# Tile-to-tile moves, another order of the ramp, and feed-forward weights prepared in slots 31 to 35, in a one-core vision tower

## The chip, the cores and the metric

One core of one Trainium2 chip runs the whole program; the other cores are idle. The metric is the device time of one execution in microseconds (us), and the kernel before is given as the median of three executions. Engines: TensorE (PE; PEld is its weight load), VectorE (DVE), ScalarE (ACT), GpSimd (POOL) and SyncE (SP), which here only issues transfers (DMAs).

## The reference, cut to what matters

Sixteen images of 256 x 256 pixels pass through three stages.

```
tokens:     3-level Haar split of the image into (h, v, d) bands and a rest
            w_l = softmax(flat(bands of level l) @ Wd_l + bd_l)      l = 1, 2, 3
            g   = sigmoid(flat(rest) @ Wa + ba)
            h   = Haar merge of the bands, each times its w_l, and the rest times g
attention:  n = layernorm(h); q, k, v = n @ W* + b*; 16 heads of 16, 256 tokens
            chunks of 64 tokens look at their neighbours; softmax; h += probs @ v
feed-fwd:   n = layernorm(h); u = fp8(relu(n @ w1.T + b1))
            h += fp16-like round(u @ fp8(w2).T + b2)
```

## The kernel before, in words

**Slots.** The order of all work is written out by hand. Every engine runs the same loop over slots -45 to 171 (`run_slots`), and in each slot it issues, in the order of its function's lines, the steps whose slot number fits. A step of image i stands in slot 8 i + OFF[name] (line 46), so an image starts every 8 slots; a step of a pair of images (the wavelet stage) in slot 16 k + TOFF[name] (line 54). The slots hold no time: an engine goes on as soon as the semaphores it waits for allow, but its own instructions never change order.

**Pairs: the token stage.** Two images are split, gated and merged together. For pair 0 the split and the merge run on DVE, for the others on POOL (`wavelet`, line 296). Between them DVE multiplies the bands with the token weights (`dot0` to `dots_3`, lines 822 to 847), PE adds the partial sums over partitions (`sums`, line 999), DVE and ACT make the gates (`logits`, `expo`, `gates`), and ACT scales the bands (`scale_deep`, `scale_1_0` to `scale_1_2`). The merge leaves the two images in the tile `merged`, with eight tokens of an image in one partition.

**Images: the front.** The layer norm needs one token in one partition. So SP stores `merged` in DRAM (four DMAs a pair, line 437) and, when they have landed, loads each image back in the other layout (two DMAs an image, lines 467 and 468). Then come `ln1_stats` (DVE), `ln1_rstd` (POOL), `ln1_norm` (DVE), `tr1` (PE transposes), `n1_out` (ACT copies the high half in fp16, DVE the rest), the products `qt` and `kt` (PE, line 901, 14 matmuls each), `q_out` and `k_out` (ACT and DVE again, into `parts_q` and `parts_k`) and `v`, `v_out`. The steps of the front are moved by `FRONT_SHIFT` for single images: image 1 comes 6 slots early, image 3 comes 4.

**The stacks.** For the scores each head needs its rows of q and k on top of each other in 64 partitions, with 16 further rows that hold masks and the place of the running maximum. SP puts the parts of q and k into DRAM in that order (three DMAs each, line 451), waits for them, and gets the finished stack with one DMA each of 512 KB (line 460). The 16 further rows are in DRAM from the start (lines 413 to 423).

**Scores.** In slots 10 to 17 of an image PE makes the scores by query (`sa`, line 912), one pair of heads (a duo) a slot, and DVE takes their maximum (line 759). There is one PSUM tile for it, so PE waits in each slot for DVE's maximum of the slot before. In slots 23 to 30 come the scores by key (`sb`, line 920), the exponentials on ACT (line 604), `pv` and `tb`. In slots 34 to 51 follow the residual, the second layer norm and the feed-forward part.

**Weights.** The attention weights (group 0) and the first feed-forward weights (group 1) are brought to a common scale and split in two fp16 halves: `max` (DVE, line 664), `sum` (PE, line 1007), `scale` (DVE), the high half (ACT, line 641), `split` (the low half, DVE, line 708). Group 0 stands in slots -20 to -9, group 1 in slots 1 to 6; the feed-forward products that need it start in slot 43.

```
for n, group in enumerate(W_GROUPS):
    for when, step in (("max", weights_max), ("scale", weights_scale), ("split", weights_lo)):
        if slot == group[when]:
            step(n, *group["matrices"])
```

**Queues.** SP issues all DMAs in one order, slot by slot, and waits there for what each needs: in a slot first `row` (the maxima of an image, which the scores by key need), then `h_store`, the puts, the gets, `load_h`, `store` of a finished image, `x_load` of a pair's pixels. POOL has `ln1_rstd`, `ln2_rstd`, `row`, `res`, `out_add` and then the wavelet steps of a slot.

Of the kernel before, what the change touches and what calls it, by code (L numbers as in the profile page):

```python
# [8 lines left out]
F32 = mybir.dt.float32  # L9
BF16 = mybir.dt.bfloat16  # L10
FP16 = mybir.dt.float16
# [34 lines left out]
OFF = dict(load_h=-7, ln1_stats=-5, ln1_rstd=-4, ln1_norm=-2, tr1=-1, n1_out=0, qt=1, q_out=2, kt=2, k_out=3, put_q=3, put_k=4,  # L46
           get_q=5, get_k=6, v=7, v_out=8, sa=10, top=18, mt=20, row=20, sb=23, pv=25, tb=26, half0=29, half1=33, res=34,
           ln2_stats=36, ln2_rstd=37, ln2_norm=39, tr2=40, n2_out=41, up0=43, up1=44, up2=45, up3=46, relu0=44, relu1=45,
           relu2=46, relu3=47, down=48, mlp=49, out_add=50, store=51)
FRONT = ("load_h", "ln1_stats", "ln1_rstd", "ln1_norm", "tr1", "n1_out", "qt", "q_out", "kt", "k_out", "put_q", "put_k",  # L50
         "get_q", "get_k", "v", "v_out")
FRONT_SHIFT = {1: -6, 3: -4}
# [3 lines left out]
            scale_1_2=-13, merge_3=-15, merge_2=-14, merge_lo=-13, merge_hi=-12, merge_even=-11, merge_odd=-10, h_store=-9)  # L56
DOT_SHIFT = {1: 3}
# [44 lines left out]

def pair_at(slot, name):
    for k in range(PAIRS):
        if slot == TOFF[name] + 16 * k + (DOT_SHIFT.get(k, 0) if name in ("dot0", "dot1", "dot2") else 0):
            return k
    return None
# [15 lines left out]
def build(nc, x, wqkv, w1, w2, wtok, small, rows, consts, bf16_ones, out):  # L123
    h_dram = nc.dram_tensor("h_dram", [IMAGES, TOK, E], F32, kind="Internal").ap()
    qk_dram = nc.dram_tensor("qk_dram", [2, STACK_BUFS, 2, ROWS, DUOS, TOK], FP16, kind="Internal").ap()
    rows_dram = nc.dram_tensor("rows_dram", [1, 2, ROWS - MAX_ROW, TOK], FP16, kind="Internal").ap()
    fixed_dram = nc.dram_tensor("fixed_dram", [2, ROWS - MAX_ROW, DUOS, TOK], FP16, kind="Internal").ap()

    with ExitStack() as ctx:
# [135 lines left out]
        h_stored = sem("h_stored")  # L265
        h_in = [sem(f"h_in{k}") for k in range(2)]
        put_done = [[sem(f"put_{t}{k}") for k in range(2)] for t in "qk"]
# [28 lines left out]
        def wavelet(engine, TT, slot, early, TS=None, STT=None):  # L296
# [87 lines left out]
            if (k := pair_at(slot, "merge_even")) is not None and mine(k, EARLY_MERGES):  # L384
                if k:
                    engine.wait_ge(h_stored, 64 * k)
                merge_cols(low[:], high[:], merged, ALU.add, 0)
# [4 lines left out]
        with nc.Block() as block:  # L392

            @block.sync
            def _(sp):
# [3 lines left out]
                def first_loads():  # L399
# [11 lines left out]
                    for at in (0, W):  # L411
# [4 lines left out]
                    sp.dma_start(fixed_dram.rearrange("a r j t -> (a r) j t"),  # L416
                                 rows_dram.rearrange("o a r t -> (o a r) t").unsqueeze(1).to_broadcast(
                                     [2 * (ROWS - MAX_ROW), DUOS, TOK])).then_inc(fixed_put, 16)
                    sp.wait_ge(fixed_put, 32)
                    for t in range(2):  # L420
                        dst = qk_dram[t, :, :, MAX_ROW:].rearrange("k g r j t -> (k g) (r j t)")
                        src = fixed_dram[t].rearrange("r j t -> (r j t)").unsqueeze(0).to_broadcast(dst.shape)
                        sp.dma_start(dst, src).then_inc(fixed_in, 16)

                def body(slot):
# [5 lines left out]
                    if (k := pair_at(slot, "h_store")) is not None:  # L431
                        sp.wait_ge(S["merged"], k + 1)
                        for n in range(2):
                            for s in range(2):
                                rows_of = h_dram[2 * k + n, :, s * P:(s + 1) * P]
                                at = n * W + s * 32
                                sp.dma_start(rows_of.rearrange("(b j) c -> b j c", j=8),
                                             merged[at:at + 32, :, :]).then_inc(h_stored, 16)

                    for t, name in enumerate("qk"):  # L440
                        if (i := image_at(slot, f"put_{name}")) is not None:
                            if i >= STACK_BUFS:
                                sp.wait_ge(got[t][i % 2], 16 * ((i - STACK_BUFS) // 2 + 1))
                            if i == 0:
                                sp.wait_ge(fixed_in, 32)
# [8 lines left out]
                    for t, name in enumerate("qk"):  # L454
                        if (i := image_at(slot, f"get_{name}")) is not None:
                            sp.wait_ge(put_done[t][i % 2], 48 * (i // 2 + 1))
                            if i >= STACK_BUFS:
                                sp.wait_ge(S["sb_done"], DUOS * (i - STACK_BUFS + 1))
                            src = qk_dram[t, i % STACK_BUFS].rearrange("g r j t -> (g r) j t")
                            sp.dma_start(stack[t][:, i % STACK_BUFS], src).then_inc(got[t][i % 2], 16)  # L460

# [680 lines left out]
```

## Time and profile before

| | us |
|---|---|
| three executions | 485.52, 479.24, 482.78 |
| median | 482.78 |
| profiled execution | 481.76 |
| its span, first to last instruction | 480.0 |
| busy: PE, DVE, ACT, POOL | 389.6, 327.3, 263.8, 218.9 |
| granted clock of TensorE, mean | 0.937 of full speed |

The span is what the rows below divide up; 1.76 us of the profiled execution lie outside it. A busy share is an average over a ramp of some 150 us, a steady part in which an image follows every 23 us or so, and a tail.

### The profile page before, as it was taken

The numbers are of one execution on the slowest core, as the hardware profiler recorded it, in microseconds if no ns is written. First come the engines' busy times: TensorE is split into PE (matmuls) and PEld (weight loads), VectorE is DVE, ScalarE is ACT, GpSimd is POOL, SyncE is SP. The second block draws the span as 40 slices with busy tenths as digits, with TensorE's granted clock in tenths as the row PEclk, the third lists the DMA queues.
The fourth block names the chain that finished last, engine by engine and source line by source line (L and its number), as shares of the span: only waits on it lengthen the run. The fifth ranks groups of instructions, "written<-read, shape, count | busy, mean of one in ns | idle before, by whom it ended". The sixth has DMA issues, their size and how long they took to land.

```text
span 480.0 us, 12219 instructions
## 1 busy us (share of the span) xinstructions
PE 389.6 (81%) x4533; PEld 250.8 (52%) x4533; DVE 327.3 (68%) x854; ACT 263.8 (55%) x500; POOL 218.9 (46%) x389
## 2 busy tenths in 40 slices
PE   0003834889878999999899999999999998998874
PEld 0001512344444666666667666767666665655663
DVE  6898578477796778887987788767666655542230
ACT  1012412225744777487748766876667575767643
POOL 9877682492484258526851643172302101022030
PEclk9999965577978999999999999999999998999998
DMA  8550590284262427243524252426333251000011
GB/s 309 240 170 6 154 278 7 76 231 127 73 180 56 139 63 210 78 144 100 166 80 145 57 166 81 144 67 178 93 109 98 88 146 39 11 23 1 25 37 30
DMA packets 52157, 53.13 MB, mean 111 GB/s; under 512 B 4465, under 2 KB 46065, under 8 KB 51825
## 3 DMA queue, kind: packets, MB, share of 16 engines
q1 hardware_dynamic: 52098, 52.34, 36.1%
q8 instruction: 37, 0.61, 0.5%
q14 instruction: 22, 0.18, 0.1%
HBM read 31.20 MB, written 22.17 MB: 111 GB/s over the span
## 4 chain that ended last, share of the span: by engine, by line
PE 49%; issue 23%; DVE 17%; DVEq 3%; POOL 3%; DMA 2%; SPq 2%; ACT 0%; POOLq 0%
PE ps_g L901 22%; PE ps_h L929 6%; PE ps_a L912 5%; PE ps_b L920 4%; PE ps_g L1056 3%; DVE tops L759 3%; DVE dot_junk L831 3%; PE ps_g L898 3%; PE ps_t L937 3%; PE ps_g L1027 2%; DVE n L818 2%; POOL w_sb L549 1%; POOL rstd L518 1%; DMA h<-h_dram 1%; DVE w_sb L818 1%
## 5 line engine op out<-in xcount | busy, mean ns | idle before, releaser
L759 DVE TENSOR_REDUCE tops<-ps_a 128x10 f32<-128x640 f32 x128 | 105.2, 822 | 64.7 <-PE ps_a L912 62.9
L604 ACT ACTIVATE probs<-ps_b,exp_scale 128x768 f32<-128x768 f32 x128 | 115.2, 900 | 15.1 <-PE ps_b L920 14.9
L901 PE MATMUL ps_g<-wqkv_sb,w 128*128 128x256 f16 x768 | 95.1, 275 | 2.8 <-DVE wqkv_sb L770 2.8
L593 ACT ACTIVATE wqkv_sb<-ps_g,small_sb,w_scales 128x256 fp8e4<-128x256 f32 x128 | 65.3, 560 | 34.5 <-PE ps_g L901 34.1
L901 PEld LDWEIGHTS ps_g<-wqkv_sb,w 128*128 128x128 f16 x768 | 71.9, 99 | 22.0 <-issue 8.8
L544 POOL TENSOR_TENSOR w_raw<-w_raw,h 128x512 f32<-128x512 f32 x16 | 20.3, 1269 | 105.5 <-DVE w_raw L794 105.4
L901 PE MATMUL ps_g<-n1t,wqkv 128*128 128x256 f16 x384 | 58.8, 294 | 0.0
L912 PE MATMUL ps_a<-stack_k,stack_q 48*64 48x128 f16 (+1 forms) x1024 | 45.4, 255 | 15.1 <-DVE tops L759 15.0
L929 PE MATMUL ps_h<-probs,vals 128*32 128x192 f32 x1024 | 57.2, 343 | 0.3 <-DVE logit L852 0.2
L920 PE MATMUL ps_b<-stack_q,stack_k 53*128 53x192 f16 x512 | 44.2, 252 | 1.6 <-ACT probs L604 1.6
L912 PEld LDWEIGHTS ps_a<-stack_k,stack_q 48*64 48x64 f16 x1024 | 19.4, 109 | 43.9 <-issue 23.1
L901 PEld LDWEIGHTS ps_g<-n1t,wqkv 128*128 128x128 f16 x384 | 34.4, 103 | 13.6 <-issue 2.4
L746 DVE TENSOR_TENSOR wqkv_sb<-ps_g,b 128x512 f16<-128x512 f32 x16 | 11.1, 692 | 37.8 <-PE ps_g L1056 37.8
L929 PEld LDWEIGHTS ps_h<-probs,vals 128*32 128x32 f32 x1024 | 27.6, 111 | 15.5 <-issue 10.7
L1056 PE MATMUL ps_g<-w_q,wqkv_sb 128*128 128x256 fp8e4 x256 | 30.6, 272 | 5.9 <-DVE vals L738 3.6
L901 PE MATMUL ps_g<-wqkv,n1t 128*128 128x256 f16 x192 | 27.3, 300 | 7.8 <-DVE vals L738 7.8
L937 PE MATMUL ps_t<-consts_sb,heads_t 128*128 128x128 f32 x128 | 28.4, 304 | 3.4 <-DVE w_raw L794 2.8
L564 ACT ACTIVATE expo<-logit 128x10 f32<-128x10 f32 x8 | 1.7, 212 | 50.9 <-DVEq L862 50.9
L1056 PEld LDWEIGHTS ps_g<-w_q,wqkv_sb 128*128 128x128 fp8e4 x256 | 24.3, 97 | 10.2 <-issue 4.5
L901 PEld LDWEIGHTS ps_g<-wqkv,n1t 128*128 128x128 f16 x192 | 19.2, 106 | 16.2 <-DVE vals L738 8.1
L831 DVE CUSTOM_DVE_ANT_0 dot_junk<-det,wtok_sb 128x768 f32<-128x768 f32 x24 | 26.6, 1120 | 0.8 <-issue 0.8
L622 ACT ACTIVATE heads_t<-ps_h 128x256 f32<-128x256 f32 x64 | 24.7, 386 | 2.0 <-PE ps_h L929 2.0
(139 smaller groups left out, 610.0 us busy)
## 6 DMA issues: line engine op xcount, KB each, us to landing
stack_q<-qk_dram SPq DMA_DIRECT2D x16, 512.0 KB, 3.8
stack_k<-qk_dram SPq DMA_DIRECT2D x16, 512.0 KB, 4.8
qk_dram<-parts_q SPq DMA_DIRECT2D x48, 128.0 KB, 1.9
qk_dram<-parts_k SPq DMA_DIRECT2D x48, 128.0 KB, 2.0
xb<-x SPq DMA_DIRECT2D x8, 512.0 KB, 3.6
h_dram<-merged SPq DMA_DIRECT2D x32, 128.0 KB, 2.7
h<-h_dram SPq DMA_DIRECT2D x32, 128.0 KB, 3.0
out<-w_sb SPq DMA_DIRECT2D x16, 128.0 KB, 1.9
```

The lines of the kernel that those rows point to most:

```text
L544: nc.gpsimd.tensor_tensor(h2[:, i % H2_BUFS], att[:], h[:, i % H_BUFS], ALU.add).then_inc(S["h2_ready"], 1)
L593: last = nc.scalar.activation(hid_q[:, f, :], general(f"up{n}")[:, (f % 2) * TOK:(f % 2 + 1) * TOK], ACT.Relu, bias=b1[:, f:f + 1], scale= ...
L604: nc.scalar.activation(probs[:, j % 4], ps_b[:, :, 0:2 * SPAN], ACT.Exp, scale=exp_scale[:, 0:1]).then_inc(S["exp_done"], 1)
L622: nc.scalar.activation(heads_t[:, g % 2, :], ps_h[:, 0:TOK], copy).then_inc(S["heads_t_ready"], 1)
L759: V.tensor_reduce(tops[:, i % 2, j::DUOS, 1:6], ps_a[:, :, 0:5 * W].rearrange("p g (c t) -> p g c t", c=5), AX_X, ALU.max).then_inc(S["max ...
L831: V.tensor_tensor_reduce(dot_junk[:, o * DA + D1:o * DA + D2], det[:, D1:D2], wtok_sb[:, o * DA + D1:o * DA + D2], 1.0, 0.0, ALU.mult, ALU ...
L901: last = mm(dst, weights(a, k), tokens(b, k), start=(bias is None and n == 0 and k == 0), stop=(n == len(HI_LO) - 1 and k == 1))
L912: last = mm(ps_a[at:at + W, g, block_ * P:block_ * P + width], q, k, start=True, stop=True)
L920: last = mm(ps_b[:, g, b * SPAN:(b + 1) * SPAN], k, q, start=True, stop=True)
L929: last = mm(ps_h[at:at + VS, b * W:b * W + SPAN], vals[:, i % VAL_BUFS, b, g * DUOS + j, :], probs[:, j % 4, g, b * SPAN:(b + 1) * SPAN], ...
L937: last = nc.tensor.transpose(dst[:, b], heads_t[:, quarter % 2, b * P:(b + 1) * P], ident)
L1056: last = mm(g[:, b * E:(b + 1) * E], hid_q[:, f, b * P:(b + 1) * P], w2_q[:, f, :], start=(f == 0), stop=(f == HID // P - 1))
```

## The change

- **Moves.** `merged` goes straight into `h`, with six DMAs an image (`move_tokens`), and the parts of q and k straight into the stacks, with six DMAs each. The DRAM tensors between them, the gets and `load_h` are gone. The 16 further rows are written into the stacks once, by four DMAs that broadcast from DRAM. `move_0` stands where `h_store` stood, `move_1` four slots later.
- **Order of the ramp.** Group 0 of the weights moves to slots -10, -9, -9 and -2. The dots, sums and gates of pair 1 move from slots -9 to -1 to slots -9 to 1, behind the first statistics. `ghost_floor` moves from slot 5 to 9.
- **Feed-forward weights.** Group 1 moves from slots 1, 3, 3, 6 to slots 31, 34, 34, 35.
- **Fronts.** Image 1 comes 1 slot early in place of 6, image 2 comes 2 slots late, image 3 comes 2 early in place of 4.

```diff
-FRONT_SHIFT = {1: -6, 3: -4}
+FRONT_SHIFT = {1: -1, 2: 2, 3: -2}
-            scale_1_2=-13, merge_3=-15, ..., merge_even=-11, merge_odd=-10, h_store=-9)
-DOT_SHIFT = {1: 3}
+            scale_1_2=-13, merge_3=-15, ..., merge_even=-11, merge_odd=-10, move_0=-9, move_1=-5)
+
+RAMP = {0: dict(move_1=-8),
+        1: dict(dot0=-9, dot1=-4, dot2=-2, dots_2=-1, dots_3=-1, sums=0, logits=0, expo=1, gates=1, scale_deep=1, scale_1_0=2,
+                scale_1_1=2, scale_1_2=2, move_0=7, move_1=8)}
-W_GROUPS = (dict(max=-20, sum=-17, scale=-10, split=-9, matrices=(0, 3)),
-            dict(max=1, sum=3, scale=3, split=6, matrices=(3, 4)))
+W_GROUPS = (dict(max=-10, sum=-9, scale=-9, split=-2, matrices=(0, 3)),
+            dict(max=31, sum=34, scale=34, split=35, matrices=(3, 4)))
-FLOOR_SLOT = 5
+FLOOR_SLOT = 9
...
+                    for t in range(2):
+                        for g in range(2):
+                            at = g * ROWS + MAX_ROW
+                            dst = stack[t][at:at + ROWS - MAX_ROW].rearrange("r k j t -> r (k j) t")
+                            src = rows_dram[0, t].unsqueeze(1).to_broadcast([ROWS - MAX_ROW, STACK_BUFS * DUOS, TOK])
+                            sp.dma_start(dst, src).then_inc(fixed_in, 16)
+
+                def move_tokens(i):
+                    k, n = divmod(i, 2)
+                    if i == 2 * k:
+                        sp.wait_ge(S["merged"], k + 1)
+                    if i >= H_BUFS:
+                        sp.wait_ge(S["h2_ready"], i - H_BUFS + 1)
+                    for s in range(2):
+                        at = n * W + s * 32
+                        for to, b, of, count in ((0, 0, 0, 16), (W, 1, 16, 8), (0, 1, 24, 8)):
+                            sp.dma_start(h[to:to + 8 * count, i % H_BUFS, b, s * P:(s + 1) * P],
+                                         merged[at + of:at + of + count]).then_inc(h_in[n], 16)
...
                             for part, ready in ((0, f"{name}_hi"), (1, f"{name}_lo")):
                                 sp.wait_ge(S[ready], i + 1)
                                 for of, block_ in (Q_BLOCKS, K_BLOCKS)[t]:
-                                    if of == part:
-                                        dst = qk_dram[t, i % STACK_BUFS, :, block_ * HD:(block_ + 1) * HD]
-                                        sp.dma_start(dst.rearrange("g d j t -> (d j) g t"),
-                                                     parts[t][:, part]).then_inc(put_done[t][i % 2], 16)
+                                    for g in range(2):
+                                        if of == part:
+                                            at = g * ROWS + block_ * HD
+                                            sp.dma_start(stack[t][at:at + HD, i % STACK_BUFS],
+                                                         parts[t][:, part, g]).then_inc(got[t][i % 2], 16)
...
+                        if slot > W_GROUPS[1]["sum"]:
+                            pe.wait_ge(S["w_scale_in"], 2)
```

The last wait stands ahead of `pv`; `sums` has the same one in place of its wait for pair 2. The waits for landed moves count 96 (six DMAs of 16) where they counted 16, 32, 48 or 64.

## Rows read from the trace of the kernel before

**Rows 1.** The page's 40 slices of 12 us: PE's busy tenths, its granted clock.
```profile
PE   0003834889878999999899999999999998998874
PEclk9999965577978999999999999999999998999998
```
**Rows 2.** Stages: length, busy us and count of PE, PEld, DVE, ACT, POOL; clock, DMA share, GB/s.
```profile
84.00:103.00 19.00, 16.63 (x113) 8.22 (x111) 10.26 (x18) 4.17 (x9) 11.46 (x20) 0.53 0.40 116
103.00:126.00 23.00, 18.81 (x249) 10.09 (x246) 18.44 (x55) 13.73 (x28) 8.80 (x24) 0.85 0.46 137
126.00:150.00 24.00, 19.77 (x220) 10.39 (x219) 19.18 (x40) 12.73 (x23) 18.15 (x27) 0.79 0.46 133
195.00:219.00 24.00, 24.00 (x313) 15.77 (x312) 19.72 (x61) 17.41 (x36) 8.82 (x25) 1.00 0.35 104
```
**Rows 3.** Timeline of the first 30 us: start, length, engine, line, operation, idle before.
```profile
13.41 0.57 PE L999 MATMUL ps_h<-dots,consts_sb 128*128 128x10 f32 x2 [13.41 <-DVEq L847]
13.53 1.74 DVE L664 TENSOR_REDUCE w_abs<-wqkv_sb 128x3 f32<-128x1536 f32 x1
15.95 0.17 DVE L852 TENSOR_TENSOR logit<-ps_h,consts_sb 128x10 f32<-128x10 f32 x1 [0.19 <-issue]
```
**Rows 4.** Timeline of the DMA queue: an issue's start and length.
```profile
27.78 2.62 SPq L437 DMA_DIRECT2D h_dram<-merged  x4
32.24 0.63 SPq L467 DMA_DIRECT2D h<-h_dram  x1
...
128.08 1.43 SPq L451 DMA_DIRECT2D qk_dram<-parts_q  x3
```
**Rows 5.** Timeline of POOL: first and last operation of two pairs' splits, the first rstd.
```profile
13.71 1.04 POOL L307 TENSOR_TENSOR low_in<-xb 128x512 f32<-128x512 f32 x1 [1.25 <-DMA xb<-x]
20.57 0.32 POOL L304 TENSOR_TENSOR det<-high_in 128x64 f32<-128x64 f32 x1
29.77 1.04 POOL L307 TENSOR_TENSOR low_in<-xb 128x512 f32<-128x512 f32 x1 [2.59 <-DMA xb<-x]
40.69 0.25 POOL L516 TENSOR_TENSOR var_eps<-mean_var,eps 128x2 f32<-128x2 f32 x1
```
**Rows 6.** Timeline of the DVE and ACT steps that the new order strings together.
```profile
32.50 3.01 DVE L708 SCALAR_TENSOR_TENSOR wqkv<-wqkv_sb,w_scales,wqkv 128x512 f16<-128x512 f32 x3
35.67 1.24 DVE L831 CUSTOM_DVE_ANT_0 dot_junk<-det,wtok_sb 128x768 f32<-128x768 f32 x1 [0.16 <-issue]
45.21 1.42 ACT L629 ACTIVATE det<-det,gate 128x16 f32<-128x16 f32 x6 [0.60 <-DVEq L878]
```
**Rows 7.** Timeline of PE: products at the low and the full clock, the first scores.
```profile
46.02 0.39 PE L898 MATMUL ps_g<-picks,bias 64*128 64x256 f16 x1 [2.04 <-DVE n1t L765]
52.08 0.83 PE L901 MATMUL ps_g<-n1t,wqkv 128*128 128x256 f16 x6
67.02 2.74 PE L901 MATMUL ps_g<-wqkv,n1t 128*128 128x256 f16 x12 [7.80 <-DVE vals L738]
69.69 0.48 PE L912 MATMUL ps_a<-stack_k,stack_q 48*64 48x128 f16 x8
89.40 1.46 PE L901 MATMUL ps_g<-n1t,wqkv 128*128 128x256 f16 x6
102.83 0.34 PE L920 MATMUL ps_b<-stack_q,stack_k 53*128 53x192 f16 x4
119.96 0.34 PE L920 MATMUL ps_b<-stack_q,stack_k 53*128 53x192 f16 x4
```
**Rows 8.** Timeline: the three long steps of the feed-forward weights.
```profile
46.53 2.28 DVE L664 TENSOR_REDUCE w_abs<-w_sb 128x1 f32<-128x2048 f32 x1
58.43 1.99 ACT L641 ACTIVATE w<-w_sb,w_scales 128x2048 f16<-128x2048 f32 x1
61.77 3.11 DVE L708 SCALAR_TENSOR_TENSOR w<-w_sb,w_scales,w 128x2048 f16<-128x2048 f32 x1
```
**Rows 9.** Timeline of DVE: the maximum of the fourth image's scores in slot 36.
```profile
132.86 0.79 DVE L759 TENSOR_REDUCE tops<-ps_a 128x10 f32<-128x640 f32 x1
```

More of the change, by code:

```diff
@@ L100, in quarter_at, with pair_slot, sums_before @@
     return (i, g) if not rest and 0 <= i < IMAGES else None
+def pair_slot(name, k):
+    return RAMP.get(k, {}).get(name, TOFF[name] + 16 * k)
 def pair_at(slot, name):
[L104 to L107, printed above, removed]
+    return next((k for k in range(PAIRS) if pair_slot(name, k) == slot), None)
+def sums_before(slot):
+    return sum(pair_slot("sums", k) < slot for k in range(PAIRS))
 def issued(slot, name, per=1):
@@ L264, in build @@
         x_in = [sem(f"x_in{k}") for k in range(2)]
-        h_stored = sem("h_stored")
         h_in = [sem(f"h_in{k}") for k in range(2)]
-        put_done = [[sem(f"put_{t}{k}") for k in range(2)] for t in "qk"]
         got = [[sem(f"got_{t}{k}") for k in range(2)] for t in "qk"]
@@ L385, in wavelet @@
                 if k:
-                    engine.wait_ge(h_stored, 64 * k)
+                    for n in range(2):
+                        engine.wait_ge(h_in[n], 96 * k)
                 merge_cols(low[:], high[:], merged, ALU.add, 0)
@@ L429, in body @@
                         sp.dma_start(dst, neg_row[:]).then_inc(row_in[i % 2], 16)
[L431 to L438, printed above, removed]
+                    for n in range(2):
+                        if (k := pair_at(slot, f"move_{n}")) is not None:
+                            move_tokens(2 * k + n)
                     for t, name in enumerate("qk"):
@@ L442, in body @@
                             if i >= STACK_BUFS:
-                                sp.wait_ge(got[t][i % 2], 16 * ((i - STACK_BUFS) // 2 + 1))
+                                sp.wait_ge(S["sb_done"], DUOS * (i - STACK_BUFS + 1))
                             if i == 0:
-                                sp.wait_ge(fixed_in, 32)
+                                sp.wait_ge(fixed_in, 64)
                             for part, ready in ((0, f"{name}_hi"), (1, f"{name}_lo")):
@@ L483, in _ @@
                 run_slots(body)
-                sp.wait_ge(h_stored, 64 * PAIRS)
                 for k in range(2):
@@ L801, in body @@
                             if count is None:
-                                dve.wait_ge(h_in[i % 2], 32 * (i // 2 + 1))
+                                dve.wait_ge(h_in[i % 2], 96 * (i // 2 + 1))
                             else:
@@ L967, in body @@
                             pe.wait_ge(S["row_ready"], n)
-                        if (n := sum(TOFF["sums"] + 16 * k < slot for k in range(PAIRS))):
+                        if (n := sums_before(slot)):
                             pe.wait_ge(S["logits_in"], n)
+                        if slot > W_GROUPS[1]["sum"]:
+                            pe.wait_ge(S["w_scale_in"], 2)
                         attend(i, g)
@@ L979, in body @@
                             pe.wait_ge(S["heads_t_ready"], quarters)
-                        if (n := sum(TOFF["sums"] + 16 * k < slot for k in range(PAIRS))):
+                        if (n := sums_before(slot)):
                             pe.wait_ge(S["logits_in"], n)
@@ L991, in body @@
                             pe.wait_ge(S["w_ready"], 1)
-                        if k == 2:
+                        if slot > W_GROUPS[1]["sum"]:
                             pe.wait_ge(S["w_scale_in"], 2)
@@ L1004, in body @@
                                 pe.wait_ge(S["w_ready"], 1)
-                            if (m := sum(TOFF["sums"] + 16 * k < slot for k in range(PAIRS))):
+                            if (m := sums_before(slot)):
                                 pe.wait_ge(S["logits_in"], m)
+                            if (m := issued(slot, "mt")):
+                                pe.wait_ge(S["row_ready"], m)
+                            if quarters:
+                                pe.wait_ge(S["heads_t_ready"], quarters)
                             mm(w_sum_ps, ones[:], w_abs[:], start=True, stop=True).then_inc(S["w_sum_done"], 1)
```

37 lines of the change are left out of this document (6 added, 31 removed).

## The prediction

> **What bounds the kernel now.** I read the page's slices first. PE is empty for the first three slices and full from the thirteenth to the thirty-seventh, and its granted clock sags in slices 7 to 12 [rows 1]. The table by stages says the same in numbers: from 195 to 219 us PE is busy 24.00 of 24.00 us at full clock, so there an image costs what PE's list costs, and nothing that SP, POOL or DVE does sooner is worth anything. Between 84 and 150 us PE is neither full nor at full clock: 0.53, 0.85 and 0.79, busy 16.6 of 19, 18.8 of 23 and 19.8 of 24, with DVE at 18.4 of 23 and 19.2 of 24 in the last two [rows 2]. So the time is ramp plus a steady part that is fixed, and whatever the ramp gains or loses up to about 150 us is carried whole to the end. I follow four marks through the ramp: the first product of image 0 (46.02), the first scores (69.69), the first scores by key of image 0 (102.83) and of image 1 (119.96) [rows 7].
>
> **Step 1, up to the first product: +0.5 us.** Group 0's maximum (1.74) leaves its place between the first dots and the logits. PE had the sums at 13.98, DVE read them at 15.95 [rows 3]; without it DVE reads at about 14.1, and `merged` is ready 1.8 earlier, at 26.0 in place of 27.8. Four stores took 2.62, 0.65 each, and the loads could start 1.84 after the last issue [rows 4]. Six moves at 0.65 and the same landing give the first image at 31.7. Before, its loads only began to be issued at 32.24, so some 4 us are gained here.
>
> They are not kept. In POOL's order the first `rstd` still stands behind pair 2's column and row splits, and it started there at 40.69, right behind them [rows 5]. These splits take 7.2 us undisturbed (13.71 to 20.89) and took 10.8 beside DVE's weight split and dots (29.77 to 40.6) [rows 5]. POOL was free 2.59 earlier, at 27.2, and waited for the pixels. Their load is issued behind the DMAs of the fixed rows, which change from DRAM copies to four broadcasts into 16 partitions; no row prices those. The pixels land between 27.2 and 29.8; I take 28.0, as SP reaches that load about a microsecond sooner. The splits I put at 8.9: DVE has two dots of 1.24 [rows 6] beside them, not the weight split. So POOL is through at 36.9 and `rstd` (1.0) at 37.9.
>
> DVE idles until then, and now has in a row: norm 0.7, dot 1.3, weight split 3.0 [rows 6] with the bias copies ahead of it 1.0, small dots 1.9, n1's low half 0.7, together 8.6. The first product starts at 46.5 against 46.02. Bounds: 27.2 + 7.2 + 1.0 + 8.6 = 44.0 and 29.8 + 10.8 + 1.0 + 8.6 = 50.2.
>
> **Step 2, from there to the first scores: 66 against 69.7.** In the old order DVE's feed-forward split (3.11, from 61.77 [rows 8]) held image 0's `v_out`, that held image 1's `v` (PE idle 7.80), and that the scores [rows 7]. Now the chain is: logits and gates 2.4, `scale_deep` with the rest's scaling on ACT 1.7 (its six small ones took 1.42 [rows 6]) ahead of `q_out` 0.6, low half 0.7, image 1's statistics 1.0, low half 0.7, dot 1.2, norm 0.7, transposes and ACT's copy 1.8, low half 0.7, dot 1.2, `v_out` 0.8, and 0.4 for hand-overs: 13.9. At 60.4 follow image 1's `qt` and `kt`, each two chains like those that took 0.83 at full clock and 1.46 at half, plus a bias matmul that starts 0.2 or 0.3 ahead of a chain [rows 7]: 3.9 or 6.9 for both. I take the middle: 65.8. The stacks are no bound here: image 0's twelve puts, at the 0.48 of an old put or the 0.65 of a store [rows 4], are issued before 60.
>
> **Step 3, from the first scores to image 1's scores by key: +3.5.** Before this took 50.3 (69.69 to 119.96 [rows 7]). New in it: k's low half of image 1 (0.7), and image 1's `v`, 2.74 at the low clock [rows 7], of which DVE covers about 1.4. Image 2's `qt` and `kt` now fall into separate slots, so that DVE waits in both for the maximum behind a 3.4 us product: 1.5. Image 3's products only move from ahead of the mark at 102.83 to behind it. Image 1 is thus at 65.8 + 50.3 + 3.5 = 119.6: no gain and no loss at this mark. At full clock throughout it would be some 3.5 less, at half clock 6 to 7 more.
>
> **Step 4, the feed-forward weights: +7.** In slots 1 to 6 they cost the 3.11 already counted. In slots 31 to 35 each score waits for DVE's maximum of the slot before. The maximum of the weights (2.28) with its drains puts 2.6 in front of slot 32's. The sum on PE adds 0.3. The scale (0.9) falls where DVE waits for image 4's `kt`: nothing; if that gap is gone, 0.9. In slot 35 the split needs ACT's high half (1.99), which comes behind ACT's `k_out`, exponential and two smaller steps; DVE reaches it about 1.6 early and then works 3.11 [rows 8]. Before, the next maximum (132.86 [rows 9]) followed on statistics without a gap, so these 4.7 are open. Sum 7.6. From below: DVE idles 4.8 of the 24 us after 126 [rows 2]; were all that usable, 2.8 would be left. I take 7, near the top, because both places are full on DVE.
>
> **Step 5, the steady part: 0.** Per image SP issues 22.5 DMAs for 16.5. At 0.65 that is 14.6 us of the 23 us period, and PE hides it. If it were not hidden, `row` would come late: it stands behind six more issues, 3.9 us, with three slots to spare. `pv`'s new wait for the scale holds for one slot only.
>
> Sum: 481.76 (span 480.0 and 1.76 outside) + 0 + 7 = 488.8. The median of the runs is 482.78, 1.0 above the profiled one; I forecast **489**.
>
> **Rivals.**
> *A low clock behind the first scores by key, slower.* From 84 to 103 us PE was busy 16.6 of 19 and was granted 0.53 [rows 2], that is, the lower level of 1.2 GHz nearly throughout. The new order has gaps of 2 us in the same slots and four products behind them. If the low level lasts to image 1's scores by key, `qt` and `kt` of image 3 and `v` of 2 and 3 cost 1.3 to 1.5 more each, 5.5, with `pv` 6 to 7: 489 + 6.5 = 495. It decides if the clock between the two marks is below 0.65. Against it: 0.85 from 103 to 126.
>
> *Full clock through the ramp, faster.* Eight products between the first scores and image 1's keys would each save 1.3 to 1.5; DVE's list leaves about 7 of these, and 1.5 of the middle in step 2: 480. Should the weights also find DVE idle (next rival), 475 or less.
> The Trainium skill, TensorE: Matmul & The Clock Gate, § Part 1, says that the throttled state is the default and activity releases it. By that alone a stage as busy as this should run at 2.4 GHz and this rival would be the forecast, 480. The row at 0.53 speaks against it; so it stays a rival.
>
> *The weights fit.* DVE's idle time takes them: 2.8 in place of 7 gives 485.
>
> *SP becomes the bound.* Behind pair 1's merge (about 60.5) come 24 issues, 15.6 at 0.65, before image 1's stacks land at 78, against its first scores at 82.5. If a put into 16 partitions were issued in twice the time (no row has one), they land at 86: +3.5, 492.
> The Trainium skill, DMA: Bandwidth & Descriptors, § Rules for kernel authors, advises one large transfer over many small ones and calls those under 64 KB mostly overhead; the new puts are 64 KB each, where the old ones were 128. No row shows one of that size into so few partitions. By that rule this rival's 492 would hold rather than 489.
>
> **How the numbers follow.** Forecast with its neighbours (485 to 492.4) 0.44, low clock (492.4 to 500) 0.24, full clock 0.18, weights fit 0.06 on their own, SP 0.04, and 0.04 for both fast rivals together. 2% is 9.7 us, about what a measurement of this kernel can tell from no change. Faster than 473.1: the two fast rivals together and a share of the full clock with an early pixel load, 0.10. Slower than 492.4: low clock, half of SP, and the forecast with the late end of step 1, 0.30. Within: 0.60. The range 477 to 498 leaves out the two fast ones together and the low clock with a late first product. The forecast's own range is 485 to 493.
>
> **What would show it.** Right: the first `rstd` directly behind POOL's splits at 36 to 39; the first product at 45 to 48; first scores at 64 to 68; image 1's keys near 120; a hole in PE of some 5 us behind DVE's 3.11 us split, and a maximum of 2.3 us ahead of slot 32's. Wrong: `rstd` waiting for the statistics (then step 1 gains 3); PE at full clock between first scores and first keys; the weight split with scores running beside it; SP issuing puts when PE already waits for the stacks.

## The result, and the profile after

The changed kernel takes 486.5 us (median of 20 executions, 482.07 to 487.9) against 482.39 for the kernel before in the same sessions (478.18 to 488.58): ratio 1.0089, 95% interval 1.0063 to 1.0115. It is slower by about 4 us, which is within 2%, and the interval lies above 1; the forecast was 489, the range 477 to 498. The profiled execution took 487.61, its span is 485.8, 5.8 more than before. That is 1.7 more than the medians differ by: the profiled execution of the kernel before lies 0.6 below its median, this one 1.1 above. What follows accounts for the 5.8.

The page's slices of PE and its granted clock, 12.1 us each, answer to [rows 1].

```profile
PE   0002655897758999899989999999999998998874
PEclk9999875579867999999999999999999999999998
```

PE now dips a second time in slices 11 and 12 (121 to 146 us), to 7 and 5 where it was at 8 and 7 before; from slice 13 on the two pages look much alike. The table by stages has the columns of [rows 2].

```profile
84.00:103.00 19.00, 15.53 (x107) 7.57 (x108) 12.82 (x21) 5.03 (x10) 16.06 (x23) 0.50 0.23 54
103.00:126.00 23.00, 17.16 (x241) 9.57 (x239) 18.22 (x54) 12.88 (x26) 4.66 (x19) 0.95 0.22 51
126.00:150.00 24.00, 18.56 (x192) 9.77 (x188) 18.51 (x38) 12.45 (x20) 17.30 (x23) 0.75 0.26 67
195.00:219.00 24.00, 22.58 (x284) 14.82 (x283) 20.14 (x57) 14.05 (x27) 13.07 (x25) 1.00 0.25 57
```

The last row stands at another point of the period of two images (172 to 195 us is 23.00 of 23), so its 22.58 is no loss.

The timeline up to the first product (start, length, engine, line, operation, idle before) answers to [rows 3 to 6] and the first of [rows 7].

```profile
14.15 0.17 DVE L844 TENSOR_TENSOR logit<-ps_h,consts_sb 128x10 f32<-128x10 f32 x1 [0.86 <-PE ps_h L993]
...
18.96 1.01 SPq L424 DMA_DIRECT2D stack_k<-rows_dram  x2
...
20.02 0.48 SPq L400 DMA_DIRECT2D xb<-x  x1
...
26.76 7.73 SPq L435 DMA_DIRECT2D h<-merged  x12
...
30.68 1.04 POOL L309 TENSOR_TENSOR low_in<-xb 128x512 f32<-128x512 f32 x1 [3.72 <-DMA xb<-x]
...
38.66 0.20 POOL L508 TENSOR_TENSOR var_eps<-mean_var,eps 128x2 f32<-128x2 f32 x1
...
39.69 0.73 DVE L810 TENSOR_SCALAR n<-h,mean_var,rstd 128x256 f32<-128x256 f32 x2 [1.90 <-POOL rstd L510]
...
42.16 2.08 DVE L700 SCALAR_TENSOR_TENSOR wqkv<-wqkv_sb,w_scales,wqkv 128x512 f16<-128x512 f32 x3
...
46.68 0.39 PE L890 MATMUL ps_g<-picks,bias 64*128 64x256 f16 x1
```

Read it from POOL: it waits 3.72 us for pixels, and the first rstd (38.66) comes directly behind its splits. DVE then waits 1.90 us for that. PE's timeline goes on with the other marks of [rows 7]: image 1's first half product, first scores, image 1's `v`, first scores by key of image 0 and of image 1.

```profile
63.05 1.46 PE L893 MATMUL ps_g<-n1t,wqkv 128*128 128x256 f16 x6
...
68.21 0.33 PE L904 MATMUL ps_a<-stack_k,stack_q 48*64 48x128 f16 x8
...
75.36 2.72 PE L893 MATMUL ps_g<-wqkv,n1t 128*128 128x256 f16 x12
...
97.94 0.50 PE L912 MATMUL ps_b<-stack_q,stack_k 53*128 53x192 f16 x4
...
117.53 0.34 PE L912 MATMUL ps_b<-stack_q,stack_k 53*128 53x192 f16 x4
```

At the last mark the changed kernel is 2.4 us ahead (119.96 before). Then comes the stretch with the feed-forward weights, which answers to [rows 8, 9]; the last line is the transposes of image 0's second layer norm.

```profile
120.73 2.29 DVE L656 TENSOR_REDUCE w_abs<-w_sb 128x1 f32<-128x2048 f32 x1
...
124.06 0.33 PE L904 MATMUL ps_a<-stack_k,stack_q 48*64 48x128 f16 x8 [3.36 <-DVE tops L751]
...
124.64 1.51 PE L921 MATMUL ps_h<-probs,vals 128*32 128x192 f32 x16
...
135.94 2.35 DVE L700 SCALAR_TENSOR_TENSOR w<-w_sb,w_scales,w 128x2048 f16<-128x2048 f32 x1 [1.38 <-ACT w L633]
...
139.28 0.48 PE L904 MATMUL ps_a<-stack_k,stack_q 48*64 48x128 f16 x8 [4.97 <-DVE tops L751]
...
151.98 1.09 PE L1025 MATMUL ps_g<-consts_sb,w_sb 128*128 128x128 f32 x4 [2.11 <-DVE n1t L757]
```

The kernel before at the same two scores, and its second transposes:

```profile
124.03 0.33 PE L912 MATMUL ps_a<-stack_k,stack_q 48*64 48x128 f16 x8 [0.90 <-DVE tops L759]
...
133.70 0.33 PE L912 MATMUL ps_a<-stack_k,stack_q 48*64 48x128 f16 x8 [1.01 <-DVE tops L759]
...
146.07 1.06 PE L1027 MATMUL ps_g<-consts_sb,w_sb 128*128 128x128 f32 x4 [1.74 <-DVE n1t L765]
```

PE stands still twice, for 3.36 and 4.97 us where it stood 0.90 and 1.01 before, because the next score needs a maximum that DVE has not made. Ahead of the first it waits behind the 2.29 us maximum of the weights, ahead of the second behind the split, for which DVE itself waits 1.38 for ACT's high half. Behind the first hole `pv` takes 1.51 where it takes 0.86 at full clock. So 2.4 ahead has become 5.9 behind at the second transposes, a loss of 8.3, of which 6.4 are the two longer waits. The spans differ by 5.8: from there to the end nothing changes in sum.

### The profile page after: what moved, and what is told of

It reads as the page before. It is cut to its first block, busy times and chain, and to the rows that moved or that the text cites. A ratio compares the mean times of both kernels' runs of the same rounds, so it can differ in the third digit from the quotient of the medians.

```text
span 485.8 us, 12312 instructions
## 1 busy us (share of the span) xinstructions
PE 392.8 (81%) x4533; PEld 252.0 (52%) x4533; DVE 329.4 (68%) x854; ACT 264.2 (54%) x500; POOL 215.8 (44%) x389
## 4 chain that ended last, share of the span: by engine, by line
PE 49%; issue 25%; DVE 12%; POOL 7%; POOLq 2%; DMA 2%; DVEq 1%; SPq 1%; ACT 1%
PE ps_g L893 22%; PE ps_h L921 6%; PE ps_a L904 5%; PE ps_b L912 4%; DVE tops L751 4%; PE ps_g L1054 3%; PE ps_g L890 3%; PE ps_t L929 2%; PE ps_g L1025 2%; DVE dot_junk L823 2%; DMA xb<-x 2%; DVE n L810 2%; POOL w_sb L541 1%; POOL rstd L510 1%; DVE vals L730 1%
## 5 line engine op out<-in xcount | busy, mean ns | idle before, releaser
L893 PE MATMUL ps_g<-n1t,wqkv 128*128 128x256 f16 x384 | 61.6, 304 | 0.0
L893 PEld LDWEIGHTS ps_g<-n1t,wqkv 128*128 128x128 f16 x384 | 35.5, 106 | 15.2 <-issue 3.6
L921 PEld LDWEIGHTS ps_h<-probs,vals 128*32 128x32 f32 x1024 | 27.8, 112 | 15.8 <-issue 10.7
L893 PE MATMUL ps_g<-wqkv,n1t 128*128 128x256 f16 x192 | 27.5, 301 | 0.0
L317 POOL TENSOR_TENSOR low<-det 128x16 f32<-128x16 f32 x7 | 1.5, 219 | 58.4 <-ACT det L622 58.4
L563 ACT ACTIVATE parts_q<-ps_g 128x512 f16<-128x512 f32 x16 | 9.5, 597 | 28.8 <-PE ps_g L893 28.8
```

What stands on the lines that cost most here:

```text
L893: last = mm(dst, weights(a, k), tokens(b, k), start=(bias is None and n == 0 and k == 0), stop=(n == len(HI_LO) - 1 and k == 1))
L921: last = mm(ps_h[at:at + VS, b * W:b * W + SPAN], vals[:, i % VAL_BUFS, b, g * DUOS + j, :], probs[:, j % 4, g, b * SPAN:(b + 1) * SPAN], ...
```

## The experiments

The theory: the weights in slots 31 to 35 cost the whole difference, and the rest of the change is worth little. The rivals: the moves on SP, the order, or the clock cost it. The table gives for each kernel, from its profiled execution, the marks of the prediction and the stretch from image 1's scores by key (*keys 1*) to image 0's second transposes (*tr2*), beside the median and the ratio to the kernel before in the same session.

| kernel | first product | first scores | keys 0 | keys 1 | tr2 | keys 1 to tr2 | span | median | ratio, 95% interval |
|---|---|---|---|---|---|---|---|---|---|
| before | 46.02 | 69.69 | 102.83 | 119.96 | 146.07 | 26.1 | 480.0 | 482.39 | |
| changed | 46.68 | 68.21 | 97.94 | 117.53 | 151.98 | 34.5 | 485.8 | 486.5 | 1.0089 (1.0063 to 1.0115) |
| 1 weights early | 46.60 | 71.44 | 100.45 | 119.87 | 147.31 | 27.4 | 479.6 | 481.25 | 0.998 (0.9952 to 1.0007) |
| 2 before, weights late | 47.76 | 68.63 | 103.69 | 120.94 | 155.07 | 34.1 | 488.9 | 492.49 | 1.0214 (1.0172 to 1.0256) |
| 3 pixels first | 43.92 | 65.42 | 94.74 | 114.72 | 149.12 | 34.4 | 481.4 | 484.05 | 1.0037 (1.0005 to 1.0069) |
| 4 weights in gaps | 47.08 | 66.89 | 96.39 | 116.79 | 142.07 | 25.3 | 474.3 | 477.25 | 0.9906 (0.9873 to 0.9939) |
| 5 gaps and pixels | 43.87 | 66.46 | 95.57 | 115.27 | 140.66 | 25.4 | 474.4 | 475.9 | 0.9879 (0.9828 to 0.9931) |
| 6 puts halved | 47.12 | 69.61 | 106.70 | 141.69 | 174.61 | 32.9 | 523.3 | 527.61 | 1.0948 (1.09 to 1.0997) |
| 7 PE kept busy | 47.52 | 66.31 | 95.42 | 116.62 | 149.45 | 32.8 | 483.3 | 484.91 | 1.0057 (1.0029 to 1.0085) |
| 8 all three | 43.85 | 62.61 | 93.69 | 114.30 | 141.76 | 27.5 | 474.0 | 474.88 | 0.9869 (0.981 to 0.9929) |
| 9 moves only | 46.26 | 72.97 | 102.54 | 119.92 | 146.04 | 26.1 | 478.5 | 482.86 | 1.0001 (0.9966 to 1.0037) |
| 10 maximum early | 46.92 | 69.66 | 99.41 | 118.80 | 148.87 | 30.1 | 482.4 | 483.88 | 1.0018 (0.9985 to 1.0051) |
| 11 all, row first | 44.07 | 62.76 | 94.57 | 113.10 | 139.22 | 26.1 | 473.0 | 474.95 | 0.983 (0.9791 to 0.987) |

Each row of marks is one execution. Up to the first product number 2 has the code of the kernel before and number 7 that of the changed kernel, and they reach it 1.7 and 0.8 us later; so a difference of a mark of less than 2 us is, by itself, not told from chance.

From tr2 to the end every kernel but number 6 takes 332.2 to 333.9 us. That is the prediction's first statement, that what the ramp gains or loses is carried whole to the end, to within 1.7 us.

### 1. The weights back in slots 1 to 6

```diff
-            dict(max=31, sum=34, scale=34, split=35, matrices=(3, 4)))
+            dict(max=1, sum=3, scale=3, split=6, matrices=(3, 4)))
```

> The changed kernel with the feed-forward weights back in slots 1 to 6; everything else of the change stays. Theory: the late place of the weights costs 8.3 us between image 1's scores by key (2.4 us earlier than in the kernel before) and image 0's second transposes (5.9 us later). Taken out of there, the weights cost at most the 3.1 us of their split ahead of image 0's v, so image 1's scores by key come at 118 to 121 and the time is 478 to 482 us, 5 to 8 under the changed kernel's 486.5. Rival: the loss lies in another part of the change (the single moves on SP, the order of the fronts, the lower clock), and the weights only happen to stand there: 485 to 487.

481.25 us, as the theory has it. PE's timeline shows both sides of the move: keys 1 (first line) come 2.3 later than in the changed kernel, the second transposes 4.7 sooner.

```profile
119.87 0.34 PE L912 MATMUL ps_b<-stack_q,stack_k 53*128 53x192 f16 x4 [0.82 <-DMA stack_q<-neg_row]
...
147.31 0.63 PE L1025 MATMUL ps_g<-consts_sb,w_sb 128*128 128x128 f32 x4 [1.21 <-DVE n1t L757]
```

All the rest of the change together (moves, order, fronts) is then 0.998 of the kernel before, with 1 inside the interval: no difference that this shows.

### 2. Only the weights late, in the kernel before

```diff
-            dict(max=1, sum=3, scale=3, split=6, matrices=(3, 4)))
+            dict(max=31, sum=34, scale=34, split=35, matrices=(3, 4)))
...
+                        if slot > W_GROUPS[1]["sum"]:
+                            pe.wait_ge(S["w_scale_in"], 2)
                         attend(i, g)
```

> The kernel before with nothing changed but the feed-forward weights, in slots 31 to 35. Theory: the ramp gains up to 3.1 us, because the split no longer stands ahead of image 0's v, and then loses about 8 to the maximum and the split ahead of two scores: 485 to 488 us against 482.4. Rival (the weights fit): DVE's idle time takes them, and only the gain is left: 479 to 482 us.

492.49 us, 10 above the kernel before and over the theory's 488. The loss in the stretch was right (34.1 against 26.1, 8.0 us, with the same hole of 4.97); the gain in the ramp was not there. PE's timeline: the wait of image 1's `v` for image 0's `vals`, then the second hole.

```profile
66.03 2.67 PE L901 MATMUL ps_g<-wqkv,n1t 128*128 128x256 f16 x12 [5.20 <-DVE vals L738]
...
142.37 0.48 PE L912 MATMUL ps_a<-stack_k,stack_q 48*64 48x128 f16 x8 [4.97 <-DVE tops L759]
```

Without the split PE still waits 5.20 us in place of 7.80 [rows 7]: two dots of 1.25 and 1.78 us still stand ahead of `vals` on DVE. The first product came 1.7 later in this profile, ahead of anything that the edit moves. Counted from it, the first scores come 2.8 sooner than before (20.9 us for 23.7), nearly the whole 3.1, but to keys 0 the kernel takes 55.9 us and the kernel before 56.8. So in the old order the early weights cost 0.9 at keys 0, by these two profiles, and not 3.1.

### 3. Pair 2's pixels ahead of the fixed rows

```diff
                             sp.wait_ge(S["cols_split"], k - 1)
                             load_x(k)
+                            if k == 2:
+                                fixed_rows()
```

`fixed_rows` holds the four broadcasts and what leads to them, which stood in `first_loads`.

> The changed kernel with the load of pair 2's pixels issued ahead of the fixed rows' four broadcasts. Theory (rstd stands behind POOL's splits, and these wait for the pixels, which waited for the broadcasts): the splits start at about 27 us in place of 30.7, the first rstd at 36.9 to 37.5, set by the statistics at 36.8, and the first product of image 0 at 44.5 to 45.2 in place of 46.7; carried to the end that is 484.5 to 485. Rival: the first product does not depend on POOL, because DVE's own list (bias columns, statistics, weight split) is as long: 46.5 and 486.5. Second rival: the gain is lost again before the first scores at 68.2, as ACT and DVE set the pace there.

484.05 us, a little under the theory's 484.5, and the first product 2.8 sooner where 1.5 to 2.2 was expected. The timeline shows the chain that the theory names: the load is issued at 7.74, POOL starts the splits when it is free, waits 0.47 for the statistics, and the product follows.

```profile
7.74 0.61 SPq L400 DMA_DIRECT2D xb<-x  x1
...
26.79 1.20 POOL L309 TENSOR_TENSOR low_in<-xb 128x512 f32<-128x512 f32 x1 [0.24 <-issue]
...
35.28 0.82 POOL L512 TENSOR_TENSOR var_eps<-mean_var,eps 128x2 f32<-128x2 f32 x1 [0.47 <-DVE mean_var L805]
...
43.92 0.39 PE L894 MATMUL ps_g<-picks,bias 64*128 64x256 f16 x1
```

At every later mark it is 2.8 to 3.2 ahead; by the medians it is 2.5, and the interval just meets the changed kernel's. The two rivals fall.

### 4. The weights in DVE's gaps

```diff
-            dict(max=31, sum=34, scale=34, split=35, matrices=(3, 4)))
+            dict(max=-3, sum=2, scale=2, split=8, matrices=(3, 4)))
```

> The changed kernel with the feed-forward weights in DVE's own idle places of the ramp: maximum in slot -3, where DVE waits 1.9 us for the first rstd, sum and scale in slot 2, where it waits 1.2 us for ACT's k, split in slot 8, where it waits 3.6 us for ACT's second q. Theory: the holes of 3.4 and 5.0 us ahead of two scores go, and what is added in the ramp is about 0.4 us for the maximum: the first scores at 68.5 to 69, the time 477.5 to 479.5 us. Rival: the places only look idle, each delay is passed on to the first scores (up to 2.3 + 0.9 + 2.4): 482 to 485. Rival: the loss is elsewhere: 486.5.

477.25 us, 9.3 below the changed kernel by the medians, and faster than the kernel before. The timeline shows the same two steps, 2.28 and 2.69 us long, and no wait of PE for a maximum behind them: after the maximum DVE goes on with the first norm 0.4 later than in the changed kernel, and the split runs beside image 1's products.

```profile
37.60 2.28 DVE L656 TENSOR_REDUCE w_abs<-w_sb 128x1 f32<-128x2048 f32 x1
...
40.06 0.74 DVE L810 TENSOR_SCALAR n<-h,mean_var,rstd 128x256 f32<-128x256 f32 x2 [0.17 <-issue]
...
62.79 2.69 DVE L700 SCALAR_TENSOR_TENSOR w<-w_sb,w_scales,w 128x2048 f16<-128x2048 f32 x1
...
63.22 0.83 PE L893 MATMUL ps_g<-n1t,wqkv 128*128 128x256 f16 x6
...
66.89 0.33 PE L904 MATMUL ps_a<-stack_k,stack_q 48*64 48x128 f16 x8
```

The expectation for the first scores (68.5 to 69) was missed on the good side: the product at 63.22 took 0.83, the changed kernel's at 63.05 took 1.46.

### 5. Both

```diff
+            dict(max=1, sum=3, scale=4, split=8, matrices=(3, 4)))
```

on top of number 3.

> Two edits on the changed kernel together: pair 2's pixels loaded ahead of the fixed rows (first product 2.8 us earlier when done alone), and the feed-forward weights in idle places of the ramp, the maximum now in slot 1, where DVE waits 2.2 us for ACT's q, sum in slot 3, scale in slot 4, split in slot 8. Theory: the two gains (2.5 and 9.3 by the medians) lie in different stretches and add up, less at most 1.2 for the scale and the split: the first scores at 64 to 65.5, the time 474 to 476 us. Rival: with the earlier first product DVE is the bound in slots 1 to 8, and the weights eat what the pixels gave: 477.

475.9 us is inside the theory's 474 to 476, but the interval overlaps with number 4's, and the first scores (66.46, where 64 to 65.5 was expected) lean to the rival: of 3.2 us at the first product 0.4 is left there. The two gains are not shown to add up.

### 6. Twice as many puts

```diff
+                                            for half in range(2):
+                                                at = g * ROWS + block_ * HD + half * HD // 2
+                                                sp.dma_start(stack[t][at:at + HD // 2, i % STACK_BUFS],
+                                                             parts[t][half * W:half * W + W, part, g]).then_inc(got[t][i % 2], 16)
```

> The changed kernel with each put of q and k into the stacks split into two of 32 KB: the same bytes, 24 puts per image in place of 12. Theory (SP's issuing is hidden in the steady part): at 0.64 an image issues 34.5 DMAs for 22.1 us of the period of 23.2, still hidden, and the ramp loses up to 2 us where image 1's moves and puts stand ahead of its first scores: 486.5 to 489. Rival (SP is already near the bound): the steady part grows, by 1 us per image or more: over 500.

527.61 us: the theory falls. The rival's "over 500" came, but its growth of the steady part, some 1 us an image, is the smaller part of it; neither had the larger part, which is lost in the ramp. An issue costs the same for half the bytes: twelve of 32 KB took 7.92, six of 64 KB 3.87 in the changed kernel. The timeline of SP and PE shows where it goes:

```profile
51.61 7.92 SPq L461 DMA_DIRECT2D stack_q<-parts_q  x12
...
93.43 0.48 PE L905 MATMUL ps_a<-stack_k,stack_q 48*64 48x128 f16 x8 [8.55 <-DMA stack_k<-parts_k]
...
139.90 0.55 SPq L442 DMA_DIRECT2D stack_q<-neg_row  x1
...
141.69 0.50 PE L913 MATMUL ps_b<-stack_q,stack_k 53*128 53x192 f16 x4 [9.70 <-DMA stack_q<-neg_row]
```

PE waits 8.55 us for image 1's stacks and 9.70 for its row of maxima, a small DMA that stands behind puts and moves of later images. Of the 37.5 us by which the span is longer, 22.6 are lost by tr2 and 14.9 behind it, where the row is late again (14.7 us in seven waits). In the changed kernel PE waits for no DMA between 46 and 160 us: SP's list is hidden there, but the margin is below 12 more issues an image.

The Trainium skill, DMA: Bandwidth & Descriptors, § Rules for kernel authors, calls transfers under 64 KB mostly overhead. For SP's time to issue this run agrees, with 0.66 against 0.65 us for half the bytes; the prediction's rival took the rule for puts of 64 KB, which are not under that size, and there its 492 did not come.

### 7. PE kept busy with unread matmuls

```diff
+KEEP_BUSY = {3: 24, 8: 8, 10: 6, 11: 8, 12: 6, 13: 6, 15: 6, 16: 6, 18: 6, 21: 8, 22: 6}
...
+                    for _ in range(KEEP_BUSY.get(slot, 0)):
+                        mm(ps_b[:, 0, 2 * SPAN:2 * SPAN + P], wqkv_16[:, 0, 0, 0, 0:P], wqkv_16[:, 0, 0, 1, 0:P], start=True, stop=True)
```

> The changed kernel with 90 matmuls of 128x128 whose results nobody reads, written into a part of PSUM that nothing uses: 24 in slot 3 and 8 in slot 8, where PE waits 4.4 and 1.4 us, 6 to 8 in each of slots 10 to 22 in which PE waits about 1 us or more. Theory (the low clock costs part of the ramp): with these the granted clock between the first scores and image 0's first scores by key rises from 0.50 to 0.62 towards 1, eight chains of 1.46 become 0.83 and image 1's second pair of products too: 480 to 484 us. Rival (DVE's list is the bound there, or the clock does not follow): 486 to 488, with image 0's first scores by key at 98 as without them.

484.91 us, between theory and rival, and its interval overlaps with the changed kernel's. In the table by stages the clock between 84 and 98 us is higher; the changed kernel's row first, then this one's, then that of number 9, which has no unread matmuls:

```profile
84.00:98.00 14.00, 10.53 (x76) 5.18 (x78) 8.64 (x15) 3.18 (x7) 11.32 (x18) 0.50 0.18 45
```

```profile
84.00:98.00 14.00, 11.21 (x98) 6.04 (x95) 9.87 (x16) 3.23 (x6) 11.66 (x17) 0.74 0.22 53
```

```profile
84.00:98.00 14.00, 9.25 (x81) 5.00 (x81) 9.67 (x23) 5.14 (x15) 7.45 (x19) 0.74 0.24 70
```

Number 4, without them too, has 0.74 there as well, and number 10 has 0.50. So it is not shown that the unread matmuls raised the clock. Keys 0 came 2.5 sooner; at keys 1 only 0.9 were left, since PE waited 1.66 us there for the row of maxima; at tr2 and in the span it is 2.5 again, by the medians 1.6. Whether the unread matmuls gave that stays open.

The Trainium skill, TensorE: Matmul & The Clock Gate, § Part 1, says that activity releases the throttle. The three rows do not decide it: PE was busy 10.53 us at 0.50, and 11.21 and 9.25 at 0.74.

### 8 and 11. All three, and the row ahead of the moves

Number 8 is number 5 with the unread matmuls of number 7. Number 11 adds:

```diff
+        2: dict(move_1=28)}
```

so that image 5's six moves are issued behind image 1's row.

> The pixels first, the feed-forward weights in idle places and the unread matmuls together. Theory: what each gives alone adds up, 470 to 474 us. Rival: with the weights placed there PE is at full clock already for longer, and the unread matmuls give nothing or cost 1: 475 to 477.

> The pixels first, the weights in idle places and the unread matmuls, and image 5's six moves issued behind image 1's row of maxima in place of ahead of it. In the run without this last edit ACT had the row at 106.7, SP issued it at 112.5, behind six puts and six moves, and PE waited 3.05 us for it. Theory: the row is issued 3.9 sooner, the wait goes, 471.5 to 473 us. Rival: DVE's maxima, which run in step with these scores, are then the bound, and the time stays at 474.5 to 475.

474.88 us lies between the theory's 474 and the rival's 475, and it is not told from number 5's 475.9. The first scores are 3.9 sooner than in number 5, but PE waits 3.05 us at keys 1. The row is ready on ACT, is issued 5.8 us later, and PE has it 1.8 after that:

```profile
106.29 0.36 ACT L608 ACTIVATE neg_row<-ps_h 16x256 f16<-16x256 bf16 x1
...
112.50 0.56 SPq L445 DMA_DIRECT2D stack_q<-neg_row  x1
...
114.30 0.34 PE L917 MATMUL ps_b<-stack_q,stack_k 53*128 53x192 f16 x4 [3.05 <-DMA stack_q<-neg_row]
```

Number 11 issues it ahead of the moves, and the wait is gone:

```profile
110.48 0.59 SPq L446 DMA_DIRECT2D stack_q<-neg_row  x1
...
113.10 0.34 PE L918 MATMUL ps_b<-stack_q,stack_k 53*128 53x192 f16 x4
```

tr2 comes 2.5 sooner, but the median stays: 474.95 is the rival's time and not the theory's 471.5 to 473. That DVE's maxima set it, as the rival has it, is not shown. The span is 1.0 shorter: from tr2 to the end number 11 takes 333.8 and number 8 332.2. Two such values, some 1.4 apart, run through the whole table (332.2 to 332.5 and 333.5 to 333.9); what sets them stays open. Both kernels beat the kernel before, by 1.3% and 1.7%.

### 9. The moves alone, in the kernel before

All of the change's edits on SP and their counts, with `FRONT_SHIFT`, `W_GROUPS`, `FLOOR_SLOT` and pair 1's dots of the kernel before; the order on PE, DVE, ACT and POOL is that of before.

> The kernel before with nothing changed but SP's list: tokens by direct moves from tile to tile, the fixed rows by four broadcasts, q and k by twelve direct puts; the order on PE, DVE, ACT and POOL is that of the kernel before. Theory: the moves by themselves are worth nothing, because the first statistics stand late in DVE's order anyway and the steady part is PE's: 480 to 484 us. Rival (SP's list is the bound in the ramp): image 0's and image 1's q and k follow on each other in the old order, 24 puts and 12 moves of 0.64 one after the other, 23 us, and the scores wait for them: 485 to 489. Second rival: tokens that arrive sooner let pair 1's work start sooner: 477 to 480.

482.86 us, ratio 1.0001: theory. PE's timeline has a lesson on marks:

```profile
70.30 2.74 PE L892 MATMUL ps_g<-wqkv,n1t 128*128 128x256 f16 x12 [9.24 <-DVE vals L729]
72.97 0.48 PE L903 MATMUL ps_a<-stack_k,stack_q 48*64 48x128 f16 x8
...
102.54 0.34 PE L911 MATMUL ps_b<-stack_q,stack_k 53*128 53x192 f16 x4
```

The first scores come 3.3 later than before, keys 0 at the same time. In between, the clock from 84 to 103 us was 0.75, where before had 0.53. A lead at the first scores is worth nothing unless it is still there at the keys.

### 10. Only the maximum early

```diff
+            dict(max=1, sum=3, scale=4, split=35, matrices=(3, 4)))
```

> The changed kernel with the maximum of the feed-forward weights in slot 1, its sum in slot 3 and its scale in slot 4; the split stays in slot 35. Theory: the maximum's share of the loss goes (2.6 and 0.3 by the sum, 3.4 by the hole in PE), the split's hole of 5.0 stays: 483 to 484 us. Rival: behind the maximum's hole PE ran at half clock for 2.6 us, so more goes, 481.5 to 482.5. Second rival: without the first hole PE runs into the second one sooner and waits longer there, so that little goes: 485.5 to 486.5.

483.88 us, theory. The stretch takes 30.1 in place of 34.5, and the split's hole in PE's timeline is untouched:

```profile
136.16 0.48 PE L904 MATMUL ps_a<-stack_k,stack_q 48*64 48x128 f16 x8 [4.97 <-DVE tops L751]
```

So the maximum costs 4.4 of the stretch, and the split the rest: 2.7 against number 1, 4.0 against the kernel before. The earlier maximum took 1.3 back at keys 1.

## Why the prediction was right

**The sum came out (488.8 for a profiled 487.61), by errors of opposite sign, which is luck:** 0 up to keys 1 was -2.4, and 7 for the weights was 8.3. Within the 0, step 2 took 2.2 more than was put and step 3 took 4.5 less. What was right is the mechanism: of step 4, where the loss lies, and of step 1. The measured 5.9 is what the spans differ by.

**Step 1 (46.5; measured 46.68).** The mechanism was right: rstd stood directly behind POOL's splits and DVE waited for it; number 3 shows it by taking the cause away. One term lay outside its bounds: the pixels landed at 30.68, not between 27.2 and 29.8. SP reached the load sooner, as assumed (20.02), but it took 10.7 us to land behind the four broadcasts, 7.1 in the kernel before; the prediction says that no row priced those. The splits (7.8 for 8.9) and DVE's weight split (2.08 for 3.0) were shorter and made up for it.

**Step 2 (65.8; measured 68.21).** The order of the chain was as written. The miss lies in the chain up to image 1's products: 13.9 was put, and it took 16.1 (46.68 to 62.74). DVE waited 1.18 us for ACT's half of image 0's k and 0.60 for the second rstd; while POOL was busy with the merge, the norm took 1.53 where 0.7 was put and the last dot 1.83 where 1.2 was. The products behind it took 5.5, and the middle between two clocks was 5.4: two chains ran at 1.46 and two at 0.83. That the middle came out is luck, since in number 4 all four ran at 0.83. Step 2's other claim, that the old order's early split held up the first scores, holds for that mark (2.8 of the 3.1 in number 2, counted from the first product) but does not carry: number 2, so counted, keeps 0.9 of it at keys 0, and number 9, whose first scores come 3.3 later, stands at -0.3 there.

**Step 3 (+3.5 from the first scores to keys 1; measured 49.3 against 50.3, so -1.0).** This step failed. Image 3's two products moved from ahead of keys 0 to behind it, as written (6.2 us of PE's time there, 6.1 here). Counted without them, the first part got 2.8 longer (29.7 against 26.9), with image 1's `v` and k's low half in it, and the second got 3.7 shorter (13.5 against 17.1), for which the prediction had put nothing. There the kernel before had waited for a maximum and then run at the low clock, 0.51 from 108.5 to 115.4 us:

```profile
107.19 0.33 PE L912 MATMUL ps_a<-stack_k,stack_q 48*64 48x128 f16 x8 [2.06 <-DVE tops L759]
```

The changed kernel has no wait above 0.83 in that part, its clock was 0.84 (98 to 117 us), and `pv` and `v` took 0.86 and 1.48, where before had 1.51 and 2.74 in part. That the moved products kept the clock up is not shown by a run of its own. One term of the 3.5 rests on a misreading: image 2's `qt` and `kt` stood in separate slots in the kernel before too (DVE waited 2.87 and 1.78 us for the scores behind them, here 3.21 and 0.45), so the 1.5 for them had no ground. The rival "full clock" had 0 for this step; -1.0 came without full clock, with 0.50 from 84 to 103 us, so it does not describe the step either. The rival "low clock behind the first scores by key" (495) needed a clock below 0.65 between keys 0 and keys 1; it was 0.84, so it did not occur. The 0.50 from 84 to 103 us, where PE was busy 15.53 of 19, did stay, as the prediction argued from the 0.53 of before.

**Step 4 (+7; measured 8.3).** The two places, the waits and their order were right: a maximum of 2.29 with 3.36 of idle PE, a split behind ACT's high half with 4.97, the scale in DVE's gap at 130.53 (followed by 0.73 of idle, so free). The shares were off: 2.9 was put for the maximum and its sum, and number 10 gives 4.4; 4.7 was put for the split, and it is 2.7 to 4.0. PE's two waits grew by 2.5 and 4.0 over those of the kernel before. Behind the first hole `pv` and a chain ran at half clock (1.51 and 1.46), which the sum did not hold. The rival "the weights fit" (485) falls: DVE's idle time of these slots took the scale and nothing else. They would have fitted elsewhere: number 4 finds gaps in the ramp for all of it.

**Step 5 (0).** Right for the changed kernel (number 9, and no wait for a DMA in the ramp). The rival "SP becomes the bound" did not occur, since a put took 0.64 and not twice that; but number 6, in which SP's puts take twice the time by their number, lost 41 us and not 3.5. The rival counted image 1's stacks alone, not the row of maxima queued behind the puts, nor the steady part. The margin at the stacks is small: in numbers 8 and 11, whose first scores come some 5.5 us sooner, PE waits 1.46 and 1.67 us for image 1's k.

## What to carry to other kernels

Where two engines alternate (PE's scores, DVE's maxima), a long step put between costs about its length and its own wait on both (here 2.5 us for a step of 2.29, 4.0 for one of 2.35 that waited 1.38), and behind the first of the two PE also ran at the low clock for a while; the same steps were free where that engine already waited for a third, and a profile's list of waits names these places. Price a change at the mark from which the kernels take the same time to the end, here the second transposes, and not at an earlier one that the clock or a queue can still undo. Count a queue's issues: it was the number of DMAs, not their bytes, that filled SP, and a small urgent one waited behind all of them.

## What the runs showed of the hardware that was not expected

A put of 64 KB into 16 partitions took 0.65 us to issue (six in 3.87), one of 32 KB into 8 partitions 0.66 (twelve in 7.92). Four broadcasts of 256 KB into 16 partitions each landed 5.3 and 9.1 us (medians) after their issue, and a load of 512 KB issued behind them landed 10.7 us later; issued ahead of them (numbers 3, 5, 8 and 11) it was not waited for. The granted clock was 0.50 from 84 to 103 us with PE busy 15.53 of 19 us, and 0.75 in number 9 with PE busy 14.25: the busier stretch had the lower clock.
